# Earlier scale of the second piece, a split first product, token centring on GpSimd, and two loads exchanged, in a metaformer layer on eight cores

### What is the reference?

```
xn = layernorm over channels(x)                      # per token
q, k, v = w_qkv @ xn                                 # (512, 1024) each, 8 heads
k = softmax over tokens(k);  q = softmax over the 64 rows of each head(q)
x = x + w_proj @ ((q v^T) k) + b_proj                # per head, no N x N matrix
t = tokens(x);  tn = layernorm over channels(t)
ll, lh, hl, hh = haar(tn);  ll = fc2(gelu(fc1(interpolate(ll))))
t = t + inverse haar(ll, lh, hl, hh)
```

### Which lines change?

For image 0, the scale of the second piece moves directly behind its inverse deviation. The first Gram product is split by rows: three of its four row groups wait for the first piece's scale alone, then comes the variance of the third piece, then the fourth row group, which waits for the second scale. One raw query moves ahead of the second product, and Gram products run one chunk later. The weights of V are loaded ahead of image 1, and steps of ScalarE, VectorE and GpSimd change places around this. For image 1's query stage, the centring of image 0's tokens goes from VectorE to GpSimd, with the mean that ScalarE has copied out of PSUM; the second token mean comes one chunk earlier, and one gather of VectorE and one first tap of ScalarE move behind the queries.

```diff
@@ SyncE
-            sp.dma_start(xb[:, 1, :, :], x_dram[1]).then_inc(x1_in, 16)
+            load_weights(V_PART)
             for t in range(2, 4):
                 transposed(0, t)
-            load_weights(V_PART)
+            sp.dma_start(xb[:, 1, :, :], x_dram[1]).then_inc(x1_in, 16)
@@ GpSimd
+            def centre_rows(h):
+
+                pool.wait_ge(t0.meaned, h + 1)
+                mean = mean_row[0][:, half(h)].unsqueeze(1).broadcast_to((P, 2, H))
+                for k in range(2):
+                    x = xb[:, 0, rows(k), half(h)]
+                    add(x, x, mean, ALU.subtract).then_inc(t0.centred, 1)
...
             first_square_sum(2)
+            first_low(1)
             weight_low(Q_PART, (0,))
-            first_low(1)
+            first_low(2)
+            weight_low(Q_PART, (1,))
+            first_low(3)
             pool.wait_ge(x1_in, 16)
             channel_pair(n1, xb[:, 1, :, :], 0)
             channel_sum(n1, 0)
-            weight_low(Q_PART, (1,))
-            first_low(2)
-            first_low(3)
             weight_low(K_PART)
...
             channel_sum(t0, 1)
             for h in range(2):
+                centre_rows(h)
+            for h in range(2):
                 square_pair(t0, sq_t0, h)
@@ ScalarE, image 1's queries
                 q_exps(1, t)
-                q_high(1, t)
                 if t == 0:
                     sum_high(t0.added, 0)
                 if t == 2:
+                    keep_mean(t0, 0, nbank[:, :], 0)
                     sum_high(t0.added, 1)
-                if t in (5, 7):
-                    sum_high(t0.sq_added, t // 2 - 2)
-                if t in (3, 5):
-                    h = t // 2 - 1
-                    keep_mean(t0, 0, nbank[:, :], h)
-                    square(t0, xb[:, 0, :, :], sq_t0, h)
-                if t in (5, 7):
-                    first_tap(5 if t == 5 else 6)
+                if t == 6:
+                    sum_high(t0.sq_added, 1)
+                q_high(1, t)
+                if t == 3:
+                    keep_mean(t0, 0, nbank[:, :], 1)
+                if t in (3, 4):
+                    square(t0, xb[:, 0, :, :], sq_t0, t - 3)
+                if t == 4:
+                    sum_high(t0.sq_added, 0)
+                if t == 5:
+                    first_tap(5)
...
+            first_tap(6)
             k_tile(1, 2)
@@ VectorE, image 0
             first_inverse(1)
+            first_scale(1)
             q_shift_chunk(0, 2)
             q_low(0, 1)
-            first_scale(1)
+            q_shift_chunk(0, 3)
             q_normal(0, 2)
-            q_shift_chunk(0, 3)
             first_inverse(2)
+            first_scale(2)
             q_low(0, 2)
             q_normal(0, 3)
-            first_scale(2)
             weight_diagonal(K_PART)
+            first_scale(3)
             q_shift_chunk(0, 4)
             q_low(0, 3)
-            first_scale(3)
@@ VectorE, image 1's queries
                 q_normal(1, t)
-                if t in (2, 5):
-                    centre(t0, xb[:, 0, :, :], xb[:, 0, :, :], nbank[:, :], t // 4)
-                if t == 4:
-                    gather(4)
...
             low_band(t0, 0, 0)
+            gather(4)
             gram_low(1)
@@ TensorE
+            def first_gram_chunk():
+
+                pe.wait_ge(xt_in[0], 32)
+                wait(pe, eq_lo_r, 0, 1)
+                pe.wait_ge(xs0, 1)
+                pe.wait_ge(w_bits, 2)
+                gram_rows(0, 0, (0, 2, 3))
+                first_variance(2)
+                pe.wait_ge(xs0, 2)
+                gram_rows(0, 0, (1,)).then_inc(g_used.sem, 1)
...
             raw_query(3, range(J))
-            gram_chunk(0, 0)
-            first_variance(2)
+            first_gram_chunk()
+            raw_query(4, range(J))
             gram_chunk(0, 1)
-            raw_query(4, range(J))
-            gram_chunk(0, 2)
             raw_query(5, range(J))
             weight_spread(K_PART)
-            gram_chunk(0, 3)
+            gram_chunk(0, 2)
...
-                        gram_chunk(b, t - 2)
+                        gram_chunk(b, t - (2 if b else 3))
                     if b == 0:
                         if t == 7:
+                            gram_chunk(b, 5)
                             mean(n1, 0)
                     else:
-                        if t in (2, 4):
-                            mean(t0, t // 2 - 1)
+                        if t in (2, 3):
+                            mean(t0, t - 2)
```

More of the change, by code:

```diff
@@ L442, in _ @@
             load_unit(5)
-            transposed(1, 4)
+            for t in range(4, CHUNKS):
+                transposed(1, t)
             load_unit(6)
-            for t in range(5, CHUNKS):
-                transposed(1, t)
             wait(sp, k_full, 1, PAIRS)
@@ L696, in keep_mean @@
             def keep_mean(norm, b, bank, h):
-                act.wait_ge(norm.centred, 2 * h + 2)
                 if b:
+                    act.wait_ge(norm.centred, 2 * h + 2)
                     wait(act, o_full, 1, J)
                 else:
+                    act.wait_ge(norm.mean, h + 1)
                     act.wait_ge(xlo1, 2)
@@ L821, in _ @@
             weight_high(Q_PART, (0,))
+            first_high(1)
             q_exps(0, 2)
-            first_high(1)
             first_guess(2)
+            q_exps(0, 3)
             q_high(0, 2)
-            q_exps(0, 3)
             weight_bound(K_PART)
+            first_high(2)
             weight_high(Q_PART, (1,))
             q_high(0, 3)
-            first_high(2)
+            first_high(3)
             q_exps(0, 4)
-            first_high(3)
+            weight_bound(V_PART)
             q_high(0, 4)
+            q_exps(0, 5)
             weight_high(K_PART, (0,))
-            q_exps(0, 5)
-            weight_high(K_PART, (1,))
             q_high(0, 5)
             q_exps(0, 6)
-            weight_bound(V_PART)
+            weight_high(K_PART, (1,))
             q_high(0, 6)
@@ L1177, in _ @@
             first_inverse(1)
+            first_scale(1)
             q_shift_chunk(0, 2)
             q_low(0, 1)
-            first_scale(1)
+            q_shift_chunk(0, 3)
             q_normal(0, 2)
-            q_shift_chunk(0, 3)
             first_inverse(2)
+            first_scale(2)
             q_low(0, 2)
             q_normal(0, 3)
-            first_scale(2)
             weight_diagonal(K_PART)
+            first_scale(3)
             q_shift_chunk(0, 4)
             q_low(0, 3)
-            first_scale(3)
             q_normal(0, 4)
             for t in range(5, CHUNKS):
-                if t == 5:
-                    weight_scale(K_PART)
-                if t == 7:
+                if t == 6:
                     weight_diagonal(V_PART)
@@ L1198, in _ @@
                 q_low(0, t - 1)
-                if t == 7:
-                    weight_scale(V_PART)
+                if t == 5:
+                    weight_scale(K_PART)
                 q_normal(0, t)
+            weight_scale(V_PART)
             q_low(0, CHUNKS - 1)
@@ L1312, in mean @@
                 if h:
-                    pe.wait_ge(norm.centred, 2)
                     if norm is t0:
                         pe.wait_ge(t0.meaned, 1)
+                    else:
+                        pe.wait_ge(norm.centred, 2)
                 elif norm is t0:
@@ L1325, in variance @@
                     wait(pe, qv_r, 1 if norm is t0 else 0, 2)
+                elif norm is t0:
+                    pe.wait_ge(t0.meaned, 2)
                 else:
                     pe.wait_ge(norm.centred, 4)
-                    if norm is t0:
-                        pe.wait_ge(t0.meaned, 2)
                 spread_sum(stat[h], sum_hi[:, h, :], sum_lo[:, h, :]).then_inc(norm.var, 1)
@@ L1383, in raw_query, with gram_rows @@
                     last.then_inc(q_full.sem, 1)
+            def gram_rows(b, t, rows_of):
+                q, x = t % DEPTH, (b * CHUNKS + t) % XT_DEPTH
+                for j in rows_of:
+                    js = slice(j * P, j * P + P)
+                    last = split3(nc, gram[j], xt_hi[:, x, js], xt_lo[:, x, js], eq_hi[:, q, :], eq_lo[:, q, :],
+                                  t == 0, t == CHUNKS - 1)
+                return last
             def gram_chunk(b, t):
@@ L1388, in gram_chunk @@
                 wait(pe, eq_lo_r, b, t + 1)
[L1389 to L1400, removed]
+                if b and t == 0:
+                    wait(pe, x1_r, 0, J)
+                gram_rows(b, t, range(J)).then_inc(g_used.sem, 1)
+            def first_gram_chunk():
[7 more added lines that the diff above has]
+                gram_rows(0, 0, (1,)).then_inc(g_used.sem, 1)
             def query_value(b):
```

### Where does the old version spend its time?

One profiled execution on the slowest core, in us unless ns is written; L12 is line 12 of the kernel. 1 busy time (PEld: TensorE's weight loads), 2 busy tenths in 40 slices (PEclk: granted clock), 3 DMA queues, 4 the chain that ended last, 5 costly groups with the idle time before them and its releaser, 6 DMA issues.

```text
span 318.5 us, 3626 instructions; the slowest of 8 cores (315.8 to 318.5 us)
## 1 busy us (share of the span) xinstructions
PE 297.8 (93%) x1328; PEld 190.1 (60%) x1328; DVE 225.2 (71%) x298; ACT 172.3 (54%) x241; POOL 161.7 (51%) x87
## 2 busy tenths in 40 slices
PE   8994998999999999999979999999899999999990
PEld 7641343444646885444324645888688788888860
DVE  0599388974979895997775647997898499522252
ACT  1458396767857601342644336562979967444410
POOL 1385685959692644614247122466354908990000
PEclk9998699999999999999979999999999999999996
DMA  6914753690040459200900001930000000053018
GB/s 175 292 67 99 265 165 67 153 305 8 2 132 0 134 95 235 84 18 10 209 12 2 0 0 26 271 101 0 2 0 0 2 0 1 2 179 86 0 55 209
DMA packets 27138, 27.58 MB, mean 87 GB/s; under 512 B 18416, under 2 KB 19568, under 8 KB 26736
## 3 DMA queue, kind: packets, MB, share of 16 engines
q1 hardware_dynamic: 27120, 27.35, 31.8%
HBM read 18.96 MB, written 4.19 MB: 73 GB/s over the span
## 4 chain that ended last, share of the span: by engine, by line
PE 71%; DVE 17%; ACT 7%; issue 2%; DVEq 1%; POOL 0%; ACTq 0%; POOLq 0%
PE ring L110 17%; PE ring L111 17%; PE ring L112 17%; DVE q_sum L1043 2%; PE ring L1380 2%; PE ring L1503 2%; PE ring L1448 2%; DVE q_max L1036 2%; PE qv_bank L112 2%; PE qv_bank L110 2%; PE qv_bank L111 2%; DVE tokens L1011 1%; DVE ring L1047 1%; ACT ring L736 1%; DVE ring L1038 1%
## 5 line engine op out<-in xcount | busy, mean ns | idle before, releaser
L1145 DVE TENSOR_TENSOR h_lo<-ring,h_hi 128x512 fp32r<-128x512 f32 x32 | 21.9, 687 | 27.8 <-PE qv_bank L112 18.3
L803 ACT ACTIVATE ring<-ring,fc1b 128x512 f32<-128x512 f32 x32 | 21.0, 658 | 29.9 <-PE ring L112 29.9
L110 PE MATMUL ring<-gq,xt_hi 128*128 128x512 f16 x64 | 25.2, 394 | 6.5 <-DVE early L1005 5.0
L1068 DVE SCALAR_TENSOR_TENSOR w<-fc_staged,interp_taps,w 128x512 f32<-128x512 f32 x24 | 26.8, 1118 | 0.6
L110 PE MATMUL ring<-xn_hi,wq_hi 128*128 128x512 f16 x64 | 24.9, 389 | 2.0 <-DVE gq L1051 2.0
L110 PE MATMUL ring<-ek_hi,mt 128*128 128x512 f32 x64 | 25.3, 395 | 0.0
L111 PE MATMUL ring<-gq,xt_hi 128*128 128x512 f16 x64 | 25.2, 393 | 0.0
L111 PE MATMUL ring<-xn_lo,wq_hi 128*128 128x512 f16 x64 | 25.0, 391 | 0.0
L112 PE MATMUL ring<-gq,xt_lo 128*128 128x512 f16 x64 | 25.0, 391 | 0.0
L112 PE MATMUL ring<-xn_hi,wq_lo 128*128 128x512 f16 x64 | 24.9, 390 | 0.0
L112 PE MATMUL ring<-ek_hi,mt 128*128 128x512 f32 x64 | 24.9, 389 | 0.0
(11 more groups left out here) (238 smaller groups left out, 815.7 us busy)
## 6 DMA issues: line engine op xcount, KB each, us to landing
fc_staged<-in_fc_rows SPq DMA_DIRECT2D x8, 1024.0 KB, 6.8
out_dram<-tokens SPq DMA_DIRECT2D x8, 512.0 KB, 4.3
tokens<-in_x SPq DMA_DIRECT2D x1, 2048.0 KB, 9.0
w<-in_fc_t SPq DMA_DIRECT2D x1, 2048.0 KB, 9.1
tokens<-in_x SPq DMA_DIRECT2D x2, 512.0 KB, 6.8
staged<-in_wqkv_t SPq DMA_DIRECT2D x2, 512.0 KB, 7.5
tokens<-in_x SPq DMA_DIRECT2D x1, 1024.0 KB, 11.7
staged<-in_wqkv_t SPq DMA_DIRECT2D x1, 1024.0 KB, 14.4
```

Source lines behind the costliest of these rows:

```text
L110: nc.tensor.matmul(out, a_hi, b_hi, start=start, stop=False, skip_group_check=skip)
L803: nc.scalar.activation(hbank[i % RING], hbank[i % RING], ACT.Gelu, bias=fc1b[:, g:g + 1]).then_inc(h_act.sem, 1)
L1068: stt(to, fc1_st[:, u % 2, i, :], coef[:, m, i:i + 1], to, ALU.mult, ALU.add).then_inc(tap, 1)
L1145: tt(h_lo[:, i % RING, :], hbank[i % RING], h_hi[:, i % RING, :].bitcast(F32), ALU.subtract).then_inc(h_lo_r.sem, 1)
```

### How long did it take before?

| | |
|---|---|
| median of 3 runs | 322.88 us (322.67 to 338.9) |
| profiled execution, its own time | 320.33 us |
| its span on the slowest core | 318.5 us |
| TensorE busy in the span | 297.8 us (93%) |
| VectorE busy | 225.2 us (71%) |
| ScalarE busy | 172.3 us (54%) |
| GpSimd busy | 161.7 us (51%) |

### What happened to the run time?

Faster: a run takes 3.5% less time than it did.

The kernel takes 311.34 us (4 runs, 310.69 to 312.29) beside 322.88 us before: a ratio of 0.9645, 95% interval 0.9613 to 0.9677, or 11.5 us less. In some executions of several of these kernels two or more cores of a die ran at a lower granted clock and the time was 5 to 12% longer; the medians, ratios and intervals from here on leave them out. The profiled execution took 311.48 us, with a span of 309.7 us on its slowest core. TensorE is busy for 294.6 us (95%), VectorE for 221.3 us, 3.9 us less, and GpSimd for 170.6 us, 8.9 us more.

A forecast was written before the change was run, and what follows sets the result against it. The prediction took TensorE to set the pace where the change acts, with VectorE's short steps close behind. Its terms summed as 322.9 - 4.7 - 3.5 = 314.7 us, 8 times in 10 within 311 to 319.5.

The forecast's parts named there:

- The first place: TensorE's 5.0 us wait on the second piece's scale: 2 us of waiting stays, 4.7 us comes back, clock included.
- The clock: Behind TensorE's 5.0 us wait for the scale: about 1.5 us of the 4.7 us gain is granted clock.
- The second place: Image 1's queries: VectorE's shorter chain removes TensorE's 2.0 us wait, plus 1.4 us of clock; counted as 3.5 us.
- The rival: Image 1's later load and GpSimd's centring make TensorE wait anew at both waits: 326 us; slower by over 2%, chance 0.03.
- The sum: Whole kernel: 322.9 us less 4.7 and 3.5 gives 314.7 us, with the gain expected to reach the end.

### Why was the prediction right, and where its reasons were not?

The direction, the two places and the range were right (311.34 us in 311 to 319.5, at its very edge); the forecast of 8.2 us was too small beside the 11.5 us measured. That the range held by 0.3 us is partly luck: the prediction left out GpSimd's order, which part of the gain hangs on, and reckoned on one core, while the metric is the slowest of eight.

**The first place: a wait of 5.0 us of TensorE for the second piece's scale.** The prediction took 2 us of waiting to stay and counted 4.7 us as coming back, clock included (its own terms, 3.0 us of waiting and 1.5 of clock, make 4.5). On core 1, 1.6 us of waiting for the transposed tokens and 0.5 for GpSimd's sum of squares stayed. The variance of the third piece and image 1's first Gram product both start 5.2 us sooner, by the median of the 8 cores, and with the edits to image 0's stage alone the kernel took 315.42 us beside 322.57, 7.2 us less. **The main cause of the faster kernel is this one**: three quarters of the first Gram product and the variance of the third piece no longer stand behind the scale, and GpSimd makes the low halves that the next query chunks need ahead of image 1's channel sum.

**GpSimd's order was missing from the reasons.** The prediction let the split and the earlier scale carry the gain through VectorE's chain. With the split of the first product alone, that variance came as early as in the whole change, 25.87 us behind the first matmul of a token mean, yet the kernel took 319.4 us: 2.3 to 3.0 us of gain, because the seventh query chunk then waited for GpSimd, which was summing image 1's channels (6.3 us). With GpSimd's order changed as well it took 316.6 to 316.7 us beside 321.56. The prediction read GpSimd only as an engine that might lose from the change.

**The clock.** Behind the first wait the prediction counted 1.5 us. Keeping TensorE busy there with 20 small matmuls of ones, and changing nothing else, gave 319.01 us beside 322.36, a ratio of 0.9903 (0.9873 to 0.9933). The trace puts 1.8 us of that at the variance of the third piece. The matmuls behind the idle stretch, of 512 columns each, started 0.43 us apart, those of the run with the filler 0.22 us apart; these are the clock's two levels, 1.2 and 2.4 GHz. The Trainium skill, "TensorE: Matmul & The Clock Gate", section "Part 1: The HAM clock gate", says that the throttled clock is the default and that activity releases it; the run with the filler agrees, with a granted clock of 1.00 where it was 0.76 (core 1, 28 to 42 us).

**The second place: VectorE's chain in image 1's queries.** The prediction counted 3.5 us, 2.0 of waiting and 1.4 of clock (which make 3.4). Measured: 3.2 us between image 1's first Gram product and its first K tile, on each of the 8 cores. The wait of 2.04 us for the low half and one of 0.64 us for a transposed chunk ahead of it both went. The clock behind them was worth 1.7 us on the four cores that lost it and nothing on the other four, so the 1.4 us of clock, read on core 1, held for half the cores. With the edits to image 1's stage alone the kernel took 317.98 us beside 322.57, 4.6 us less. As the reason, the prediction named the centring, 4.7 us of VectorE, and the gather together, and called that more than enough. It was: with the gather, its load and one first tap moved, and the centring left on VectorE, both waits went and the kernel took 318.17 us, as near to 317.98 as the runs can tell. In the trace the other edits of that part, the centring on GpSimd among them, save 0.9 us more by the MLP's mean. The move to GpSimd costs GpSimd 9.3 us for VectorE's 4.7, a factor of 2.0. The Trainium skill, "GPSIMD Engine Reference", section "4.1 Engine selection", calls two-input elementwise work on GpSimd about twice as slow as on VectorE; the trace agrees.

**The rival.** The prediction's way to 326 us was that image 1's later load would hold up GpSimd's low halves of K, and that the centring on GpSimd would hold up ScalarE, so that TensorE would wait anew. Neither came about: image 1's load let GpSimd wait 1.08 us on core 1, but no wait of TensorE for K's low halves is in the list. ScalarE's waits for GpSimd's sums in image 1's query stage were 2.3 us in all, and TensorE has no wait there.

**The sum.** At the MLP's mean the cores' medians give 9.6 us, while the times give 11.5. The difference lies in the slowest core, which alone sets the time. In 39 later runs of the kernel before, the span of the median core is 317.4 us and that of the slowest 320.5; in the 4 runs of the changed kernel they are 307.8 and 309.6 (medians over the runs). So the median core gains 9.6 us and the slowest 10.9: the slowest core now lies 1.8 us behind the median one, not 3.1. In those 39 runs the slowest core had a granted clock of 0.979 and the fastest 0.990 (medians over the runs), so the clock that only some cores lose is a likely source of that spread; no run takes it apart. The remaining 0.6 us lie between the runs of before, which these 39 put at 322.3 us and the first ones at 322.88.

### What carries over to other kernels?

A wait of the bottleneck engine can be worth its own length and the clock behind it, but removing it pays only as far as the next engine's order allows: after the first wait is gone, look which engine produces the next operand, and what that engine does first. When several steps leave a crowded engine, try the cheapest one alone; here moving one gather, with its load and a first tap, removed both waits at the second place without the centring. Read a clock loss on every core before counting it, since the slowest core sets the time. Where a wait can't be removed yet, filler matmuls sized to end before the wait does can keep the clock, as 20 did here, and filler that is too long eats all that it saves, as 40 did.

### What was not expected of the hardware?

Twenty calls of a small matmul of ones, 40 records in 4.63 us, made the kernel 3.1 to 3.4 us faster; forty of them, 80 records in 9.1 us, made it 0.4% slower. And the same idle time need not cost the same clock: before the change, TensorE was busy for 22.2 to 22.3 of the 25 us around the second wait on each of the 8 cores, with a granted clock of 0.93 on four of them and 1.00 on the other four. The four that lost it took 66.5 to 66.6 us from image 1's first K tile to the MLP's mean, the others 64.9 to 65.1.
